# Mode mixing with the weights as moving operands in four column groups, and the first image's row gather moved into the same stage

## The edit

The weights are laid out anew on the host: `mix_w` as 17 slices of 128 partitions x 8 KB, and `spec_w` as 17 slices of 2 x 33 partitions x 8 KB. Each mode's 32 stationary columns are now made from `modes` on VectorE (real, imaginary, negated real and zeros for 8 images), and the weights move past them, 64 columns for a mode and 512 for a spectral product. Four quarters of the modes go to four column groups of TensorE. There is one block with semaphores for the whole stage and a ring of three weight buffers. The results leave by 12 + 60 stores, each from 8 partitions. The negated copy comes from the products rather than from a VectorE pass over the result. The gather of image 0 moves into this stage, into a buffer that `forward_modes` uses for its rows before; the summing of the gathered rows stays in the first block of `fuse_images`.

```diff
+    gathered = ctx.enter_context(nc.sbuf_tensor("row_gathered", [P, H, C], F32))
+    row_got = [ctx.enter_context(nc.semaphore(f"row_got{k}")) for k in range(4)]
     with ExitStack() as keep:
         modes = keep.enter_context(nc.sbuf_tensor("modes", [P, 2, B, NM], F32))
         magsum = keep.enter_context(nc.sbuf_tensor("magsum", [C, B], F32))
-        forward_modes(nc, a, gn, modes, magsum, indices)
-        mix_modes(nc, a, modes, magsum, scratch)
-    fuse_images(nc, a, gn, scratch, indices)
+        forward_modes(nc, a, gn, modes, magsum, indices, gathered)
+        mix_modes(nc, a, modes, magsum, scratch, indices[:, 0, :], gathered, row_got)
+    fuse_images(nc, a, gn, scratch, indices, gathered, row_got)
...
-        xh = sb("fm_xh", [P, C, W])
+        xh = space[:].rearrange("p h c -> p (h c)").rearrange("p (c w) -> p c w", w=W)
...
-        pe.wait_ge(row_got[k], 16 * 32)
+        if row_got:
+            pe.wait_ge(row_got[k], 16 * 32)
...
-def mix_modes(nc, a, modes, magsum, scratch):
...
+def mix_modes(nc, a, modes, magsum, scratch, idx, gathered, row_got):
+    NS, T, GM, RING, PER = 17, 8, NM // 4, 3, 4
+    with ExitStack() as ctx:
+        sb, ps, sem = allocators(nc, ctx)
+        stream = sb("mm_stream", [P, 8192])
+        wt = [stream[:, 2048 * i:2048 * i + 2048].rearrange("p (g t o) -> p g t o", g=4, t=T) for i in range(RING)]
+        lo = [stream[:, 6144 + 1024 * i:7168 + 1024 * i].rearrange("p (g t s b) -> p g t s b", g=4, t=T, s=4) for i in range(2)]
+        se = [stream[:, 4096 * i:4096 * i + 4096].rearrange("p (r n) -> p r n", r=2) for i in range(2)]
+        sw = [sb(f"mm_sw{i}", [P, 4, 512]) for i in range(RING)]
+        me = sb("mm_me", [P, C, GM])
+        fe = sb("mm_fe", [B, 32])
+        fet = sb("mm_fet", [P, 32])
+        ones = sb("mm_ones", [C, 1])
+        ident = sb("mm_ident", [B, B])
+        v = sb("mm_v", [B, 8])
+        fidx = sb("mm_fidx", [B, 1], I32)
+        small = ps("mm_small", [P, 512])
+        acc = ps("mm_acc", [P, 2, 512])
+        spec = [ps(f"mm_spec{r}", [P, 2, 512]) for r in range(2)]
...
+        SLICES = [(u, min(PER, NS - u)) for u in range(0, NS, PER)]
+        with nc.Block() as block:
+            @block.sync
+            def _(sp):
+                sp.dma_start(ident[:], a["ident"][0:B, 0:B]).then_inc(ident_in, 16)
+                for s in range(NS):
+                    if s >= RING:
+                        sp.wait_ge(mode_done, s - RING + 1)
+                    sp.dma_start(wt[s % RING].rearrange("p g t o -> p (g t o)"), a["mix_w"][s]).then_inc(wt_in[s % RING], 16)
+                sp.wait_ge(mode_copied, NS)
+                for g in range(4):
+                    for s in range(3):
+                        sp.dma_start(scratch["mixed"][:, s, 0:C, GM * g:GM * g + GM], me[32 * g + 8 * s:32 * g + 8 * s + 8, :, :]).then_inc(modes_stored, 16)
+                for n, (u, count) in enumerate(SLICES):
+                    sp.wait_ge(re_copied, u + count)
+                    sp.wait_ge(im_copied, u + count)
+                    for g in range(4):
+                        for s, r, row in ((0, 0, 0), (1, 1, 0), (2, 0, 8)):
+                            flat = scratch["mixed"][:, s, C + 16 * g:C + 16 * g + 16, :].rearrange("b c m -> b (c m)")
+                            sp.dma_start(flat[:, 512 * u:512 * (u + count)], se[n % 2][32 * g + row:32 * g + row + 8, r, 0:512 * count]).then_inc(spec_stored[n % 2], 16)
+                sp.wait_ge(modes_stored, 12 * 16)
+                for i in range(2):
+                    sp.wait_ge(spec_stored[i], 12 * 16 * len(SLICES[i::2]))
+            @block.scalar
+            def _(act):
+                for u in range(RING):
+                    for r in range(2):
+                        act.dma_start(sw[u][64 * r:64 * r + 33, :, :], a["spec_w"][u, r]).then_inc(sw_in[u], 16)
+                for s in range(NS):
+                    act.wait_ge(mode_done, s + 1)
+                    nc.scalar.copy(me[:, :, T * s:T * s + T].rearrange("p o t -> p t o"), acc[:, s % 2, :].rearrange("p (t o) -> p t o", t=T)).then_inc(mode_copied, 1)
+                for u in range(NS):
+                    act.wait_ge(spec_done, u + 1)
+                    if u + RING < NS:
+                        for r in range(2):
+                            act.dma_start(sw[u % RING][64 * r:64 * r + 33, :, :], a["spec_w"][u + RING, r]).then_inc(sw_in[u % RING], 16)
+                    n = u // PER
+                    if n >= 2 and u % PER == 0:
+                        act.wait_ge(spec_stored[n % 2], 12 * 16 * (n // 2))
+                    nc.scalar.copy(se[n % 2][:, 0, 512 * (u % PER):512 * (u % PER) + 512], spec[0][:, u % 2, :]).then_inc(re_copied, 1)
+            @block.gpsimd
+            def _(pool):
+                pool.wait_ge(chain, 8)
+                pool.indirect_dma_start(out=fe[:], out_offset=None, in_=a["sp_emb"],
+                                        in_offset=bass.IndirectOffsetOnAxis(ap=fidx[:, 0:1], axis=0)).then_inc(fe_got, 16)
+                gather_rows(pool, scratch["table"], idx, gathered, row_got)
+                pool.wait_ge(fe_got, 16)
+            @block.tensor
+            def _(pe):
+                pe.wait_ge(chain, 1)
+                nc.tensor.matmul(small[0:B, 0:1], magsum[:], ones[:], start=True, stop=True).then_inc(sum_done, 1)
+                def mode_products(s):
+                    pe.wait_ge(wt_in[s % RING], 16 * (s // RING + 1))
+                    pe.wait_ge(lo_set, s + 1)
+                    if s >= 2:
+                        pe.wait_ge(mode_copied, s - 1)
+                    for t in range(T):
+                        for g in range(4):
+                            last = nc.tensor.matmul(acc[32 * g:32 * g + 32, s % 2, C * t:C * t + C], lo[s % 2][:, g, t, :, :].rearrange("p s b -> p (s b)"),
+                                                    wt[s % RING][:, g, t, :], start=True, stop=True, skip_group_check=True)
+                    last.then_inc(mode_done, 1)
+                def spectral_products(u):
+                    pe.wait_ge(sw_in[u % RING], 32 * (u // RING + 1))
+                    if u >= 2:
+                        pe.wait_ge(re_copied, u - 1)
+                        pe.wait_ge(im_copied, u - 1)
+                    for g in range(4):
+                        for r in range(2):
+                            last = nc.tensor.matmul(spec[r][32 * g:32 * g + 32, u % 2, :], fet[64 * r:64 * r + 33, :], sw[u % RING][64 * r:64 * r + 33, g, :],
+                                                    start=True, stop=True, skip_group_check=True)
+                    last.then_inc(spec_done, 1)
+                for s in range(NS):
+                    mode_products(s)
+                pe.wait_ge(ident_in, 16)
+                pe.wait_ge(fe_got, 16)
+                nc.tensor.transpose(small[0:32, 8:8 + B], fe[:], ident[:]).then_inc(fe_turned, 1)
+                pe.wait_ge(fe_set, 7)
+                for u in range(NS):
+                    spectral_products(u)
+            @block.vector
+            def _(dve):
+                def stationaries(s):
+                    if s >= 2:
+                        dve.wait_ge(mode_done, s - 1)
+                    m = modes[:].rearrange("p v b (g m) -> p v b g m", g=4)[:, :, :, :, T * s:T * s + T]
+                    for vv in range(2):
+                        nc.vector.tensor_copy(lo[s % 2][:, :, :, vv, :].rearrange("p g t b -> p b g t"), m[:, vv])
+                    nc.vector.tensor_scalar(lo[s % 2][:, :, :, 2, :].rearrange("p g t b -> p b g t"), m[:, 0], -1.0, None, ALU.mult).then_inc(lo_set, 1)
+                link(dve, chain, 1, nc.vector.memset(ones[:], 1.0))
+                for i in range(2):
+                    last = nc.vector.memset(lo[i][:, :, :, 3, :], 0.0)
+                last.then_inc(zeroed, 1)
+                stationaries(0)
+                stationaries(1)
+                dve.wait_ge(sum_done, 1)
...
+                nc.vector.memset(fet[:], 0.0).then_inc(fe_set, 1)
+                dve.wait_ge(fe_set, 1)
+                for r in range(2):
+                    nc.vector.memset(fet[64 * r + 32:64 * r + 33, 0:8], 1.0).then_inc(fe_set, 1)
+                nc.vector.memset(fet[32:33, 8:16], -1.0).then_inc(fe_set, 1)
+                for s in range(2, NS):
+                    stationaries(s)
+                dve.wait_ge(fe_turned, 1)
+                nc.vector.tensor_copy(fet[0:32, 0:8], small[0:32, 8:8 + B]).then_inc(fe_set, 1)
+                nc.vector.tensor_scalar(fet[0:32, 8:16], small[0:32, 8:8 + B], -1.0, None, ALU.mult).then_inc(fe_set, 1)
+                nc.vector.tensor_copy(fet[64:96, 0:8], small[0:32, 8:8 + B]).then_inc(fe_set, 1)
+                for u in range(NS):
+                    dve.wait_ge(spec_done, u + 1)
+                    n = u // PER
+                    if n >= 2 and u % PER == 0:
+                        dve.wait_ge(spec_stored[n % 2], 12 * 16 * (n // 2))
```

(87 more changed lines are left out.)

## The computation

```python
lo = xf[:, :, :MX, :MY]                                    # B=8, C=64, MX=32, MY=17
wc = (mhf_wr + 1j * mhf_wi).astype(lo.dtype)               # [NH=4, C, OPH=16, MX, MY]
of = jnp.einsum('biXY,hioXY->bhoXY', lo, wc).reshape(Bq, Cq, MX, MY)
...
mag = jnp.abs(lo).mean(axis=(1, 2, 3))
fidx = (mag * 1000.0).astype(jnp.int32) % NPAT_F
fe = sp_emb[fidx]                                          # [B, 32]
re = (fe @ sp_wr + sp_br).reshape(Bq, Cq, MX, MY)
im = (fe @ sp_wi + sp_bi).reshape(Bq, Cq, MX, MY)
...
spatial = jnp.moveaxis(se_emb[idx] @ se_w + se_b, -1, 1)   # one table row per pixel
```

## Baseline

| | |
|---|---|
| time, median of 3 runs | 11493.13 us (11484.59 to 11507.61) |
| profiled execution: its time | 11485.05 us |
| profiled execution: span | 11483.3 us |
| TensorE matmul busy | 8070.7 us (70%) |
| VectorE busy | 6592.0 us (57%) |
| GpSimd busy | 4738.7 us (41%) |
| mean DMA rate | 55 GB/s |

### Profiler output for the unedited kernel

How to read it: one execution, slowest core, us unless ns; L and a number is a source line. 1 busy time by engine, 2 the same in 40 slices (tenths; PEclk the granted TensorE clock), 3 DMA queues, 4 the chain that set the end, 5 groups by cost and what they waited for, 6 DMA issues and landing times. The chain is left out here.

```text
span 11483.3 us, 107785 instructions
## 1 busy us (share of the span) xinstructions
PE 8070.7 (70%) x36435; PEld 4368.1 (38%) x36436; DVE 6592.0 (57%) x9234; ACT 2144.9 (19%) x3096; POOL 4738.7 (41%) x2911
## 2 busy tenths in 40 slices
PE   5777773878767757757793857758497886087877
PEld 4555563555533323322231222212122221065656
DVE  3666300222238878877794857768487887433333
ACT  2333200333231001000111111111111111033332
POOL 0000004777611111117795866758387876012112
PEclk8777655878878878889896978879698997598999
DMA  4333453343332232221101101010201010923222
GB/s 78 59 59 59 68 70 55 94 117 99 92 82 55 57 64 53 57 60 28 30 1 29 25 23 31 15 39 1 53 1 31 1 30 18 193 62 85 62 76 72
DMA packets 760602, 626.42 MB, mean 55 GB/s; under 512 B 267028, under 2 KB 647103, under 8 KB 758706
## 3 DMA queue, kind: packets, MB, share of 16 engines
q1 hardware_dynamic: 683676, 566.09, 23.0%
q0 software_dynamic: 37408, 43.07, 1.5%
q10 hardware_dynamic: 39024, 10.62, 0.7%
HBM read 458.44 MB, written 161.12 MB: 54 GB/s over the span
## 5 line engine op out<-in xcount | busy, mean ns | idle before, releaser
L1598 POOL TENSOR_TENSOR df_work<-df_work 128x1024 f32<-128x1024 f32 (+1 forms) x1280 | 3065.5, 2395 | 791.2 <-DVE df_work L1657 560.2
L1657 DVE TENSOR_TENSOR df_work<-df_pmix,df_x 128x1024 f32<-128x1024 f32 (+1 forms) x1664 | 1888.8, 1172 | 352.0 <-PE df_pmix L1523 349.7
L1523 PE MATMUL df_pmix<-df_work,df_mix 32*128 32x512 f32 x6400 | 1376.5, 680 | 290.4 <-DVE df_work L1625 205.5
L1497 PE MATMUL df_pa<-df_x,df_field_taps 128*114 128x512 f32 x2304 | 1177.2, 632 | 189.2 <-PEq L43 92.5
L607 POOL DMA_INDIRECT fu_gathered<-embedding_table,fu_idx x1024 | 985.4, 962 | 400.5 <-issue 333.3
L1523 PEld LDWEIGHTS df_pmix<-df_work,df_mix 32*128 32x128 f32 x6400 | 393.8, 192 | 1218.2 <-DVE df_work L1657 762.7
L1154 POOL TENSOR_TENSOR sm_prod<-sm_prod,sm_raws 128x512 f32<-128x512 f32 x128 | 222.6, 1739 | 1525.9 <-DVE sm_prod L1146 1525.9
L1511 PE MATMUL df_pspread<-df_fields,df_spread 115*128 115x512 f32 x1536 | 770.0, 640 | 0.0
L2287 POOL TENSOR_TENSOR ci_tiles<-ci_tiles,ci_nb 128x512 f32<-128x512 f32 x128 | 133.6, 1044 | 1512.8 <-DMA ci_tiles<-map_x 1512.8
L1497 PEld LDWEIGHTS df_pa<-df_x,df_field_taps 128*114 128x114 f32 x2304 | 371.6, 181 | 938.7 <-issue 911.3
L1088 PE MATMUL sm_conv<-sm_x,sm_w 128*128 128x512 f32 x1280 | 601.0, 616 | 135.5 <-DVE sm_prod L1146 109.2
(11 more groups left out here) (461 smaller groups left out, 13011.5 us busy)
## 6 DMA issues: line engine op xcount, KB each, us to landing
ci_tiles<-map_x SPq DMA_DIRECT2D x512, 128.0 KB, 2.6
df_x<-map_x SPq DMA_DIRECT2D x18, 2112.0 KB, 21.5
fm_x<-arg_x SPq DMA_DIRECT2D x18, 2080.0 KB, 21.3
fm_xh<-arg_x SPq DMA_DIRECT2D x72, 512.0 KB, 11.4
in_x<-map_x SPq DMA_DIRECT2D x18, 2048.0 KB, 21.7
sm_x<-map_x SPq DMA_DIRECT2D x16, 2080.0 KB, 20.9
fu_x<-arg_x SPq DMA_DIRECT2D x16, 2048.0 KB, 18.7
fu_work<-arg_x SPq DMA_DIRECT2D x256, 128.0 KB
```

The costliest lines, as they stand in the source:

```text
L1497: last = nc.tensor.matmul(t.pa[0:FIELDS, :], t.field_taps[:, tap, :], x[:, 1 + 4 * k + ky:5 + 4 * k + ky, 1 + kx:1 + kx + W], start=(tap = ...
L1523: last = nc.tensor.matmul(t.pmix[:, (STEPS * k + j) % 2, i, :], t.mix[part][row:row + STRIP, e, :], t.coefs[row:row + STRIP, part, :], sta ...
L1598: nc.gpsimd.tensor_tensor(acc, acc, product(k, j), ALU.add).then_inc(s["pool_added"], 1)
L1657: nc.vector.tensor_tensor(out, src, shifted(k, row, col, distance, len(which)), ALU.mult).then_inc(s["mix_read"], 1)
```

## A guess before measuring

It took mixing and the first fusing block to lie on the path to the end, with no overlap across stages: 290 us less in mixing plus 120 from the gather, 410 in sum, giving 11,083 us, range 11,030 to 11,150.

## Measured

New time over old: 0.957, so faster.

The changed kernel took 11000.62 us (median of 4 runs, 10995.48 to 11003.56) against 11491.33 us before on the same chip (4 runs, 11484.59 to 11507.61): 490.7 us less, ratio 0.957 (95% interval 0.955 to 0.959). The forecast was 11,083 us with a range down to 11,030 us. The direction was right; the gain was larger than the range allows.

A forecast was written before the change was run, and what follows sets the result against it.

The forecast's parts named there:

- spectral products: In mixing: 272 records of 512 columns at the output product's 290 ns, 79 us.
- The moved gather: Image 0's gather, 160 us, fits beside mixing's products; some 40 us stay behind the constants against 160: 120 less.
- mode phase: First part of mixing, mode products and their weight loads: 115 to 140 us, bound by weights and products alike.
- load rate: Weights, first spectral slices and gather in mixing load at some 190 KB per us, needing about 121 us.
- product rate: Mode products in mixing: at most 118 ns a record, about 129 us for 1088, less if column groups overlap.
- all 4 MB of the gather: The gather's 4 MB counted with weights and first spectral slices in the mode phase's loads, about 121 us together.
- nothing overlaps across stages: Mixing and the first fusing block lie on the path to the end; what they lose the kernel loses.
- spectral phase with its tail: Second part of mixing, spectral products with stores running beside them: taken as 100 us.
- the worry named for it: Mixing's stores, 6.4 MB from eight partitions at a time, are the doubtful part: 120 us in series.
- slow story: Mixing's 72 eight-partition stores take 10 us each in series, 720 us; kernel about 11,700 us; slower given 0.02.

## Looking back

### Why the prediction was right in direction and too small

**The cause of the gain.** Mixing had been bound by TensorE's matmul records: 3264 in 374 us, 114.5 ns each, at a granted clock of 1.2 GHz. With the new layout and the old products the kernel kept its time (11482.77 against 11486.57 us). With two of the three products of each mode left out as well, mixing fell from 512.7 to 242.8 us. In the change the spectral products need 272 records of 512 columns, 32.8 us, where there were 2176, and the 1088 mode records, spread over four column groups, take 31.9 us, where the same number took 130.7 us in the run that had only them. So TensorE's time in mixing falls from 374 to 65 us: 309 of the 342 us by which mixing fell. One block in place of eight chunks does away with the 131 us of waits at the borders, but waits for weights and stores came in their place: outside its products mixing lasted 144 us before and 111 after. No run changes the blocks alone. The moved gather gave the other large part: with it put back alone the kernel took 11128.58 us, 128 us more.

The stretches of the two profiled executions account for the whole difference of 481.5 us:

| stretch | before | predicted | after | change, us |
|---|---|---|---|---|
| up to mixing | 1315.4 | the same | 1319.1 | +3.7 |
| mixing | 517.9 | 230 | 176.1 | -341.8 |
| constants, up to the first fusing block | 24.0 | the same | 23.3 | -0.7 |
| first fusing block | 169.6 | some 40 | 36.4 | -133.2 |
| all behind it | 9456.4 | the same | 9446.9 | -9.5 |

The first fusing block is counted from its first gather before and from its image load after; before, that load stood 0.7 us ahead of the gather.

**What failed: the rates of the mode phase, the load rate above all.** The prediction gave this phase 115 to 140 us, bound by weights and products alike, and all of mixing 230 us. The phase took 65 us, from 1319 to 1384 us of the span, and mixing 176.1. Both rates that it reckoned with were too low: the load rate by nearly half, the product rate by three quarters.

- The load rate, 190 KB per us (195 GB/s), came from an image load, whose two DMAs fill 64 partitions each. The new weights fill 128 partitions, and in the middle of the phase all transfers together ran at 351 to 368 GB/s. With each slice loaded in two halves of 64 partitions the rate was 200 GB/s, the phase took 111 us, near the forecast, and the kernel took 11049.25 us, 48.6 us more and inside the forecast's range. So this one rate is the largest part of the 82 us by which the forecast missed: the figure was a measured one, of a load of the wrong shape. The Trainium skill, page "SBUF — State Buffer", section "Door 1: The DMA port swizzle", says that DMA bandwidth goes by the ports that the partitions reach and that 64 partitions from 0 reach only half; its section "Can I just issue two DMAs to hit both halves?" says that two such transfers do not add up. The trace agrees: 200 GB/s in halves, 360 whole.
- The product rate, 118 ns a record, came from products of the kernel before. In four alternating column groups a record took 29.3 ns at mostly 1.2 GHz; with neighbouring products in one group, 50.6 ns at mostly 2.4 GHz. That run took 11004.67 us, the same within the spread, though mixing itself lasted 9.6 us longer in its profiled execution: the loads bind the phase, and TensorE, busier in that run, was granted the higher clock. So this rate was further off and mattered less. The Trainium skill, page "TensorE: Matmul & The Clock Gate", section "Part 3: Packing small matmuls", says that matmuls on different tiles of the array run concurrently; the 29.3 ns at the lower clock agree.
- The prediction also charged all 4 MB of the gather to this phase, 22 us at its rate. The gather runs on to 1483 us of the span, and 49 of its 128 issues fall in the phase.

**What held.** That nothing overlaps across stages, so that time saved there is saved at the end: the second image's gather starts 472 us earlier and the end comes 481.5 us earlier. The spectral phase with its tail was forecast at 100 us and took 111, and the worry named for it was the right one: the stores from eight partitions hold the queue for 55 and 52 us, 107 us in series, where the forecast had 120. That these are near is in part luck. The forecast took the 5.0 us in which a 272 KB store of the kernel before landed as its time in series, but those left 128 partitions, three issued within 1.8 us; the new ones hold the queue for 4.6 us each. That the eight partitions are what makes them slow, no run shows. The spectral products, forecast at 79 us, are busy for 32.8 us only; that did not shorten the phase, since the stores end later (1492 us of the span against some 1480). The slow story, 720 us of stores, was far off.

**The gather.** Forecast as 120 us, measured as 133 us in the block and 120.7 us net in a run where the gather alone was put back. The block before was 170 us, not 160: some 10 us lie between its last gather and the next block. And the gather costs mixing 13.5 us, 10 of them in the stores of the mode results and few in the loads, to which the forecast had charged it.

**The rest.** Mixing misses by 52 us in the sum, the block by 13. The 9.5 us behind the block have no part of the change in them that the traces name; they stay unexplained. The same stretch took 9435.6 to 9449.6 us in the profiled executions of three variants of the changed kernel with the same code behind the block, so single executions differ by as much. That the medians differ by 490.7 us and the two profiled executions by 481.5 lies in the spread of single executions too (11484.59 to 11507.61 us before).

### What to carry to other kernels

Take a load rate from a row of the same shape, partitions above all: the same bytes came at 360 GB/s into 128 partitions and at 200 into 64, with DMA engines about fully busy in both. Before rewriting a stage of many small matmuls, count the records and what each costs: here the layout alone gave nothing, while fewer and wider spectral products, and mode products in alternating column groups, turned 374 us of TensorE into 65. After such a change the next bound stands close behind (loads, then stores from eight partitions, then the gather's end), so by this trace a further gain in products would be worth little until those move.

### What the runs showed that was not expected

- TensorE was busy for 374 us of 482 in mixing before and yet held at 1.2 GHz throughout (granted clock 0.50). In the run whose neighbouring products share a column group it was granted 0.67 of the full clock in the 10 us up to 1335, in which it was busy for 6.6 us, then 0.90 and 1.00, and this made up for most of the lost overlap of groups.
- A run that changes values can change the time of a layer far behind it: with the spectral half at zero the third layer took 145.7 us less, since one more image skipped a branch.
- A store of 272 KB from eight partitions occupied the issuing queue for 4.6 us on average (12 in 55 us), so stores queued behind it started late. Without the gather beside them the same 12 held it for 45 us.
